# One PSUM bank and one exponential per head, banks shared between scores and maxima, value products step by step

**Profiler page.** One profiled execution on the slowest core, in us unless ns is written; L12 is line 12 of the kernel. 1 busy time (PEld: TensorE's weight loads), 2 busy tenths in 40 slices (PEclk: granted clock), 3 DMA queues, 4 the chain that ended last, 5 costly groups with the idle time before them and its releaser, 6 DMA issues.

```text
span 2111.2 us, 37995 instructions
## 1 busy us (share of the span) xinstructions
PE 2041.4 (97%) x13076; PEld 879.8 (42%) x13076; DVE 1596.6 (76%) x2884; ACT 1283.7 (61%) x1619; POOL 860.2 (41%) x1240
## 2 busy tenths in 40 slices
PE   7999999999999999999999999999999999999988
PEld 5433433444434443445433444334443344433334
DVE  6788788887777777887877778798677777787724
ACT  1446667656666666766566566766657566576672
POOL 3644252435325344254534325353443534411332
PEclk9999999999999999999999999999999999999999
DMA  5521123132212313222231312422123231210121
GB/s 145 132 72 56 59 64 116 39 101 75 75 52 66 103 58 89 75 86 62 76 106 59 87 44 61 126 65 79 59 77 90 58 107 51 88 55 25 55 94 43
DMA packets 120543, 159.82 MB, mean 76 GB/s; under 512 B 30746, under 2 KB 82586, under 8 KB 120346
## 3 DMA queue, kind: packets, MB, share of 16 engines
q1 hardware_dynamic: 118480, 154.18, 24.7%
q10 hardware_dynamic: 1872, 3.21, 0.7%
HBM read 88.89 MB, written 50.85 MB: 66 GB/s over the span
## 4 chain that ended last, share of the span: by engine, by line
PE 73%; ACT 10%; DVE 7%; issue 6%; DMA 2%; SPq 1%; POOL 1%; ACTq 0%; DVEq 0%; POOLq 0%
PE banks L933 20%; PE banks L918 17%; PE banks L896 16%; ACT probs L1025 8%; PE banks L851 5%; PE banks L862 5%; DVE chunk_max L1170 4%; PE banks L894 3%; PE banks L878 3%; PE banks L814 2%; SPq L633 1%; PE banks L803 1%; DVE stats L1074 1%; ACT L1025 1%; DMA stack_k<-split 1%
## 5 line engine op out<-in xcount | busy, mean ns | idle before, releaser
L1170 DVE TENSOR_REDUCE chunk_max<-banks 128x1 f32<-128x512 f32 (+3 forms) x2240 | 1398.3, 669 | 379.7 <-PE banks L896 364.7
L1025 ACT ACTIVATE probs<-banks 128x1024 f32<-128x1024 f32 (+3 forms) x1280 | 1070.0, 899 | 486.6 <-PE banks L918 372.2
L896 PE MATMUL banks<-stack_k,stack_q 96*128 96x512 bf16 (+3 forms) x2560 | 819.5, 350 | 16.8 <-DVE chunk_max L1170 11.3
L918 PE MATMUL banks<-stack_q,stack_k 99*128 99x512 bf16 (+3 forms) x2560 | 685.5, 349 | 19.4 <-ACT probs L1025 10.5
L933 PE MATMUL banks<-probs,v_one 128*17 128x512 f32 (+3 forms) x5120 | 526.5, 531 | 2.4 <-issue 0.8
L896 PEld LDWEIGHTS banks<-stack_k,stack_q 96*128 96x128 bf16 x2560 | 245.6, 97 | 345.8 <-DVE chunk_max L1170 131.9
L918 PEld LDWEIGHTS banks<-stack_q,stack_k 99*128 99x128 bf16 x2560 | 219.0, 98 | 284.3 <-ACT probs L1025 143.2
L1310 POOL TENSOR_SCALAR_AFFINE_SELECT probs<-probs 128x512 f32<-128x512 f32 x256 | 163.7, 641 | 374.5 <-ACT probs L1025 373.2
L933 PEld LDWEIGHTS banks<-probs,v_one 128*17 128x17 f32 x5120 | 120.2, 97 | 282.9 <-issue 218.5
L894 PE MATMUL banks<-diag_mask,ident_bf 128*128 128x128 bf16 x1024 | 201.6, 223 | 8.8 <-DVE chunk_max L1170 4.2
L894 PEld LDWEIGHTS banks<-diag_mask,ident_bf 128*128 128x128 bf16 x1024 | 98.6, 98 | 158.7 <-DVE chunk_max L1170 62.4
(11 more groups left out here) (133 smaller groups left out, 1173.5 us busy)
## 6 DMA issues: line engine op xcount, KB each, us to landing
split<-parts SPq DMA_DIRECT2D x64, 384.0 KB, 2.8
stack_q<-split SPq DMA_DIRECT2D x384, 64.0 KB, 2.3
stack_k<-split SPq DMA_DIRECT2D x354, 64.0 KB, 2.2
sums<-o_raw SPq DMA_DIRECT2D x64, 256.0 KB, 2.3
rot<-raw SPq DMA_DIRECT2D x246, 64.0 KB, 2.0
xin<-x SPq DMA_DIRECT2D x16, 512.0 KB, 4.9
heads_t<-sums SPq DMA_DIRECT2D x26, 256.0 KB
mid<-x SPq DMA_DIRECT2D x13, 512.0 KB, 4.1
```

The lines of the kernel that those rows point to most:

```text
L896: mm = nc.tensor.matmul(bank[:, n * wide:(n + 1) * wide], stack_q[u % 2][0:SPLIT_ROWS, t, h + n, j * P:(j + 1) * P], stack_k[u % 2][0:SPLI ...
L918: mm = nc.tensor.matmul(scores_bank[h][:, w0:SPAN], stack_k[u % 2][0:ROWS, j // SUB, h, (j % SUB) * P:(j % SUB + 1) * P], stack_q[u % 2][0 ...
L1025: nc.scalar.activation(probs[:, g % PROBS, 2 * pair:2 * pair + 2, w0:SPAN], scores_pair[pair][:, :, w0:SPAN], ACT.Exp).then_inc(s_exp, 1)
L1170: nc.vector.tensor_reduce(to, bank[:, 0:count * wide].rearrange("p (h n) -> p h n", h=count), AX.X, ALU.max).then_inc(s_emptied["DVE"], 1)
```

**Old kernel.**

| | before |
|---|---|
| time, median of 3 | 2114.51 us (2112.7 to 2115.5) |
| the profiled execution's own time | 2112.94 us |
| its span | 2111.2 us |
| PE busy | 2041.4 us, 97% |
| DVE busy | 1596.6 us, 76% |
| ACT busy | 1283.7 us, 61% |
| POOL busy | 860.2 us, 41% |
| granted PE clock, mean | 0.994 |

**Reference program.**

```python
# x: (4, 2048, 256); heads = 16; head_dim = 16
qkv = layernorm(x) @ w_qkv
Q, K = apply_rope(Q), apply_rope(K)
attn = einsum('bqhd,bkhd->bhqk', Q, K) * head_dim ** -0.5
attn = softmax(where(causal, attn, -1e9), axis=-1)
out = einsum('bhqk,bkhd->bqhd', attn, V).reshape(B, S, 256)
x = x + out @ w_proj + b_proj
real = layernorm(x) @ cos(theta + theta_noise)
imag = layernorm(x) @ sin(phi + phi_noise)
x = x + sqrt(real * real + imag * imag)
```

**Change tried.**

- The scores of a step no longer fill two pairs of banks with one exponential for each pair. They fill one bank at a time: one head for steps over 256 columns, two heads for 256, four for 128. Each bank has one exponential.
- The ring of three banks and the four score banks become seven banks from which each item takes an empty one: scores from banks 0 to 3, everything else from banks 2 to 6. Banks 2 and 3 serve both.
- The planner treats value products one step at a time (`VALUES` 1 in place of 2).
- Filler matmuls at the start and the end of the kernel write the output bank, and are counted with slightly other constants.

```diff
-RING = 3
+RING = 7
 PROBS = 4
-VALUES = 2
+VALUES = 1
...
-FILLER = 0.22
+FILLER = 0.19
...
+def chunks(g):
+
+    many = 1 if width(g) > SPAN // 2 else 2 if width(g) > P else HG
+    return [(h, many) for h in range(0, HG, many)]
...
-TILED = ("values",)
+PASSES = {"values": "columns"}
+
+SCORE_BANKS = range(0, 4)
+OTHER_BANKS = range(2, 7)
...
-                for pair in range(2):
-                    job(("scores", g, pair), "PE", 0.01 + 2 * wide / 2400, at, [before_score, ("rows", u, t), ("exp", g - 1, pair), *([] if g else [("ones",)])])
-                    before_score = ("scores", g, pair)
+                for n, (h, many) in enumerate(chunks(g)):
+                    job(("scores", g, n), "PE", 0.01 + many * wide / 2400, at, [before_score, ("rows", u, t), *([] if g else [("ones",)])])
                     g4 = g - PROBS
-                    job(("exp", g, pair), "ACT", 0.06 + 2 * wide / 1200, at, [before_score, ("values", g4 - g4 % VALUES)])
+                    prev = ("exp", *before_score[1:]) if before_score else None
+                    before_score = ("scores", g, n)
+                    banked["scores", g, n] = ("exp", g, n), ("scores", g, n)
+                    job(("exp", g, n), "ACT", 0.06 + many * wide / 1200, at, [("scores", g, n), prev, ("values", g4 - g4 % VALUES)])
+                    last_exp = ("exp", g, n)
...
-            n = min((n for n in range(RING) if not held[n] or held[n] in done), key=lambda n: done.get(held[n], 0.0))
-            item = banked[name][1]
-            bank[item], prior[item] = n, held[n][1] if held[n] else None
-            held[n] = banked[name]
+            release, item = banked[name]
+            empty = sorted((n for n in (SCORE_BANKS if name[0] == "scores" else OTHER_BANKS) if not held[n] or held[n] in done), key=lambda n: done.get(held[n], 0.0))
+            bank[item] = empty[0]
+            prior[item] = [held[empty[0]]] if held[empty[0]] else []
+            held[empty[0]] = release
...
-                def scores(g, pair):
+                def scores(g, n):
...
-                    if g > 0:
-                        pe.wait_ge(s_exp, 2 * (g - 1) + pair + 1)
-                    for h in (2 * pair, 2 * pair + 1):
-                        mm = nc.tensor.matmul(scores_bank[h][:, w0:SPAN], stack_k[u % 2][0:ROWS, j // SUB, h, (j % SUB) * P:(j % SUB + 1) * P],
-                                              stack_q[u % 2][0:ROWS, t, h, w0:SPAN], start=True, stop=True)
+                    bank = bank_of(("scores", g, n))
+                    for a in range(many):
+                        mm = nc.tensor.matmul(bank[:, a * wide:(a + 1) * wide], stack_k[u % 2][0:ROWS, j // SUB, first + a, (j % SUB) * P:(j % SUB + 1) * P],
+                                              stack_q[u % 2][0:ROWS, t, first + a, w0:SPAN], start=True, stop=True)
                     mm.then_inc(s_scores, 1)
...
-                def exps(g, pair):
-                    w0 = first_column(g)
-                    act.wait_ge(s_scores, 2 * g + pair + 1)
-                    if g >= PROBS and pair == 0:
+                def exps(g, n):
+                    w0, wide = first_column(g), width(g)
+                    first, many = chunks(g)[n]
+                    act.wait_ge(s_scores, FILLS[g] + n + 1)
+                    if g >= PROBS and n == 0:
                         act.wait_ge(s_av, g - PROBS + 1)
-                    nc.scalar.activation(probs[:, g % PROBS, 2 * pair:2 * pair + 2, w0:SPAN], scores_pair[pair][:, :, w0:SPAN],
-                                         ACT.Exp).then_inc(s_exp, 1)
+                    bank = psum[BANK["scores", g, n]][:, 0:many * wide].rearrange("p (h n) -> p h n", h=many)
+                    nc.scalar.activation(probs[:, g % PROBS, first:first + many, w0:SPAN], bank, ACT.Exp).then_inc(s_exp, 1)
```

More of the change, by code:

```diff
@@ L96, in masked @@
     return SUB * TURN[u, t] + j - SUB * t + 1
+FILLS = list(accumulate((len(chunks(g)) for g in range(len(STEPS))), initial=0))
 WORK = list(accumulate(map(width, range(len(STEPS))), initial=0))
@@ L173, in with_bank @@
     def with_bank(name, last, engine, took, at, after=()):
-        banked[name] = ("out", last)
+        banked[name] = ("out", last), last
         job(("out", last), engine, took, at, [last, *after])
@@ L240, in plan @@
                 job(("fetch_k", u, c), "ACT", 3.6, at, [("keep", u, c)], 2.2)
-            job(("fetch", u, c), "SP", 2.7 if i < HELP else 5.4, at, [("keep", u, c), ("scores", LAST_STEP.get(u - 2), 1)], 2.2)
+            job(("fetch", u, c), "SP", 2.7 if i < HELP else 5.4, at, [("keep", u, c), ("scores", LAST_STEP.get(u - 2), 0)], 2.2)
         elif kind == "v":
@@ L272, in plan @@
             projected = [("qk", UNITS - 1, SPANS - 1, KT - 1), ("v", PAIRS - 1, SPANS - 1, SUB - 1)]
-            free = [[], projected, *[[("scores", LAST_STEP[UNITS - 2], 1)]] * 2][finish_set(n)]
+            free = [[], projected, *[[("scores", LAST_STEP[UNITS - 2], 0)]] * 2][finish_set(n)]
             stored = ("store", unit - (n == FINAL), t)
@@ L322, in plan @@
                 at, wide = UNITS * WORK[g] / WORK[-1], width(g)
-                for pair in range(2):
-                    job(("scores", g, pair), "PE", 0.01 + 2 * wide / 2400, at, [before_score, ("rows", u, t), ("exp", g - 1, pair), *([] if g else [("ones",)])])
-                    before_score = ("scores", g, pair)
+                for n, (h, many) in enumerate(chunks(g)):
+                    job(("scores", g, n), "PE", 0.01 + many * wide / 2400, at, [before_score, ("rows", u, t), *([] if g else [("ones",)])])
                     g4 = g - PROBS
-                    job(("exp", g, pair), "ACT", 0.06 + 2 * wide / 1200, at, [before_score, ("values", g4 - g4 % VALUES)])
+                    prev = ("exp", *before_score[1:]) if before_score else None
[3 more added lines that the diff above has]
+                    last_exp = ("exp", g, n)
                 if j >= SUB * t:
-                    job(("mask", g), "POOL", 0.66, at - 0.1, [("exp", g, 1)])
+                    job(("mask", g), "POOL", 0.66, at - 0.1, [last_exp])
                 if g % VALUES == VALUES - 1:
@@ L332, in plan @@
                     job(("values", first), "PE", 4 * sum(map(width, range(first, g + 1))) / 2400, at,
-                        [before_values, ("exp", g, 1), *(("mask", n) for n in range(first, g + 1)), ("lift", *last),
+                        [before_values, last_exp, *(("mask", n) for n in range(first, g + 1)), ("lift", *last),
                          *(("out", ("v", u // 2, k, SUB - 1)) for k in range(t + 1))])
@@ L361, in choice @@
             if name in banked:
-                if all(o and o not in done for o in held):
+                empty = [done.get(held[n], 0.0) for n in (SCORE_BANKS if name[0] == "scores" else OTHER_BANKS) if not held[n] or held[n] in done]
+                if not empty:
                     continue
-                at = max(at, min(done.get(o, 0.0) for o in held if not o or o in done))
+                at = max(at, min(empty))
             if name[0] == "out" and line[e][0] != name:
                 continue
-            change = e == "PE" and exact == (name[0] not in TILED)
+            change = e == "PE" and exact != PASSES.get(name[0])
             stick = STICK * change if free[e] - since < RUN else 0.0
@@ L378, in plan @@
         if e == "PE":
-            if exact != (name[0] in TILED):
+            if exact != PASSES.get(name[0]):
                 since = start
-            if out["PE"] and (("scores", 0, 0) not in done or ("lift", *SCORED[-1]) in done):
-                fillers[name] = max(0, int((start - free["PE"] - OPEN) / FILLER))
-            exact = name[0] in TILED
+            if out["PE"] and (("scores", 0, 0) not in done or done.get(("lift", *SCORED[-1]), start) < start):
+                fillers[name] = max(0, int((start - free["PE"] - (OPEN if ("scores", 0, 0) not in done else 0.0)) / FILLER))
+            exact = PASSES.get(name[0])
         ready[e].remove(name)
@@ L398, in plan @@
             left[f] -= 1
-            ready_at[f] = max(ready_at.get(f, 0.0), done[name])
+            ready_at[f] = max(ready_at.get(f, 0.0), free[e] if jobs[f][0] == e and e in ("PE", "ACT") else done[name])
             if left[f] == 0:
                 ready[jobs[f][0]].append(f)
-    return out, bank, prior, {item: jobs["out", item][0] for item in bank}, fillers, done
+    return out, bank, prior, {item: jobs["out", item][0] for item in bank if item[0] != "scores"}, fillers, done
 ORDER, BANK, PRIOR, READER, FILLERS, ENDS = plan()
@@ L495, in layer_kernel @@
         last_heads = turned
[L497 to L500, removed]
+        out_bank = psum[RING]
         s_wqk = [sem(f"query_key_weights_loaded{n}") for n in range(2)]
@@ L629, in fetch_slots @@
                     if u >= 2:
-                        sp.wait_ge(s_scores, 2 * LAST_STEP[u - 2] + 2)
+                        sp.wait_ge(s_scores, FILLS[LAST_STEP[u - 2] + 1])
```

(38 more changed lines are left out.)

**After the run.** The edit hardly moved the run time (-0.25%).

The changed kernel takes 2106.64 us (median of 7, 2102.79 to 2112.79), the kernel before 2113.44 us in the same comparison (7 runs, 2110.67 to 2115.5). The ratio is 0.9975, 95% interval 0.9965 to 0.9985: 7 us faster, where 39 us were forecast. The profiled execution of the changed kernel took 2102.79 us, its span is 2101.0 us, against 2111.2 us before.

A forecast was written before the change was run, and what follows sets the result against it. PE was taken to bound the kernel by its matmul pace, with the matmuls unchanged. From 2114 us, 70 us of bank waits went off and 30 us of turns came on: about 2075 us, range 2015 to 2130 us.

The forecast's parts named there:

- Bank waits fall by 70 us.: PE's waits for score and maxima banks, put at about 140 us, were to shrink by 70 us.
- Single steps may turn PE up to 320 more times, 30 us likely.: Value products step by step: up to 320 more PE turns would cost 75 us; 30 us taken, as steps behind are often ready.
- the slow way out that was feared: Nearly every step its own turn, shared banks returning only 30 us of waits: about 2155 us; slower by over 0.2%: 0.22.
- ACT (ScalarE) pays 160 to 240 us, off the path.: Some 960 more exponentials raise ACT from 1284 to about 1500 us, under three quarters of the span, mostly off the path.
- Maxima get up to five banks in place of three.: Shared banks give maxima up to five banks, not three; part of the 70 us fewer bank waits.

**Why the prediction was wrong.**

The forecast was 2075 us, with a gain of 39 us from two terms: 70 us fewer waits for banks, 30 us more turns of PE (TensorE) between value products and other work. The kernel took 2106.64 us, a gain of 7 us.

- **The main cause of the small gain.** PE loses 47 us less ahead of scores and maxima. VectorE's normalisations, which now fall beside long GpSimd operations and end only behind them, take 18 us of it back as a standstill of PE, and half-clock stretches take another 18 us, half of them in the first 200 us and of open cause. With GpSimd's long operations cut to 8 columns in both kernels, the changed one takes 2058.73 us and the kernel before 2101.99 us: 43 us of gain in place of 7. This is the step that failed: the sum had only the terms of the instructions that the diff changes, and put at nothing what a new order of everything else brings.
- **"Bank waits fall by 70 us."** Right in kind, too large in size. The 140 us of such waits that the estimate started from were near what the matmul starts show before, 133 us. But the half that was to go was a guess: the score banks gave 37.6 us (71.9 to 34.3), the maxima only 9.1 (61.4 to 52.3). The waits of the weight loads, on which the estimate leaned, don't show such a change: for scores they rose from 143 to 190 us while PE's real loss halved.
- **"Single steps may turn PE up to 320 more times, 30 us likely."** Wrong in size: 302 turns became 285, and their cost rose by 7 us. The planner still runs up to five steps in one turn. So the slow way out that was feared, nearly every step its own turn, didn't come about. With value products in twos again, the kernel took 2135.25 us, 29 us more than the changed kernel.
- **The two terms cancelled, by luck.** Forecast were 70 less 30, 40 us; the traces show 47 less 7, also 40 us. Both sizes were 23 us too large.
- **"ACT (ScalarE) pays 160 to 240 us, off the path."** The path was right, and so was the size when the records are added one by one: 1151 us of exponentials became 1342. But records of consecutive exponentials overlap: seven of 512 columns took 3.75 us in a row, 0.54 us each, where a record is 0.61 us. ACT's busy time rose by only 66 us (1283.7 to 1350.2), and not to about 1500. That ACT isn't the limit shows in the run with GpSimd's work cut: same exponentials, 48 us less.
- **"Maxima get up to five banks in place of three."** The change rests on this: without the shared banks it took 2184.08 us, 77 more.
- **The clock had no term.** In the profiled executions PE loses 18 us more at half clock than before. About 9 of them lie in the first 200 us and are the same with GpSimd's work cut; what brings them on is open. The four stretches between 200 and 1900 us follow standstills behind normalisations, and are gone with that cut, which lowered the loss at half clock from 23.0 to 13.1 us in all.

Planning the normalisation at 3.2 us in place of 1.4 us gave 11 us (2095.66 us) in the full kernel. PE lost 16 us around normalisations in place of 32, so part of the loss could be had back by the planner's table alone; one run of one new order doesn't exclude that other shifts in the order helped.

**What to carry to other kernels.**

Read PE's loss from start to start of its matmuls, not from busy shares or from the waits of weight loads, and book it by what comes next: freed waits and new ones then stand side by side. Where a list scheduler orders all engines, a change of banks or of grain reorders work that it never touches, so look for instructions of unchanged shape whose median changed. A short `tensor_scalar` of VectorE from SBUF to SBUF, as these normalisations are, can last as long as the GpSimd operation that it falls beside; plan it at its real length, and keep it away from work that PE waits for.

**What the runs showed of the hardware.**

- A VectorE `tensor_scalar` of 256 columns, SBUF to SBUF, took 0.40 us alone and up to 2.44 us beside GpSimd, and all 70 slow ones of the two traces ended 143 to 154 ns behind the end of a GpSimd operation. Reductions of 512 columns from PSUM kept a mean of 0.685 and 0.684 us, and none took over 0.701 us.
- In the 200 to 1900 us of the changed kernel, each of four single standstills of PE of 2.2 to 2.7 us began 2 to 5 us ahead of a stretch of 3.4 or 6.8 us at half clock; with those standstills gone, the same order ran there at full clock throughout. But not every such standstill brings a drop: without the shared banks there were six of 2.1 to 2.7 us in these 1700 us, and only three were followed by one within 5 us. The kernel before had two drops without any standstill of over 1 us ahead.
